# Node ranks counted for 128 consecutive numbers at a time, over two spans of columns

## The edit

Ranks are counted for node numbers t*128 to t*128+127 in visit t, rather than for the nodes of a sorted tile. The keys lie between two margins of 3072 columns filled with 3e38, so that a span of 3072 columns before and one behind the own 128 can be taken at any t. Keys before count if at most mine, keys behind if less, and the own 128 in two short passes, with a triangle for ties. The ranks are stored to memory by node number, and the dense layer starts with 25 indirect DMAs that fetch them into `info`. The key is no longer carried in `info`.

```diff
 # order_nodes
-            v.wait_ge(sems["keys"], 1)
-            v.tensor_copy(info[:, :, 3].bitcast(F32), key[:]).then_inc(sems["info"], 1)
+            v.memset(info[:, :, 3], 0).then_inc(sems["info"], 1)
 # dense_layer, GpSimd, first instructions
+            for t in range(T):
+                pool.indirect_dma_start(out=kp["info"][:, t, 3:4], out_offset=None, in_=dr["ranks"],
+                                        in_offset=bass.IndirectOffsetOnAxis(ap=kp["info"][:, t, 0:1], axis=0),
+                                        bounds_check=NP - 1, oob_is_err=False).then_inc(sems["ranked"], 16)
...
             root(0)
+            pool.wait_ge(sems["ranked"], 16 * T)
 # relation_layer, queue of SyncE
-            sp.dma_start(key_all[:], on_all(dr["keys"])).then_inc(loaded, 16)
+            sp.dma_start(keys[:, OTHERS:OTHERS + NP], on_all(dr["keys"])).then_inc(loaded, 16)
...
             for b in range(BASES):
                 sp.dma_start(bases[:, b, :, :], halves(io["L1_gnn_bases"][b])).then_inc(loaded, 16)
+            with nc.allow_non_contiguous_dma(reason="one word per node"):
+                sp.dma_start(key_own[:], dr["keys"].rearrange("(t p) -> p t", p=P)).then_inc(ranks_stored, 16)
...
+            sp.wait_ge(ranked, T)
+            with nc.allow_non_contiguous_dma(reason="one word per node"):
+                sp.dma_start(dr["ranks"].rearrange("(t p) a -> p (t a)", p=P), ranks[:]).then_inc(ranks_stored, 16)
+            sp.wait_ge(ranks_stored, 32)
 # relation_layer, VectorE
             def rank_key(st, t, place):
+                first = OTHERS + t * P
+                own = keys[:, bass.ds(first, P)]
                 if place == 0:
-                    st.add(v.tensor_copy(mine[:, 0:1], kp["info"][:, bass.ds(t, 1), 3].bitcast(F32)))
-                    st.do(v.tensor_copy(mine[:, 1:2], kp["info"][:, bass.ds(t, 1), 0]))
-                    st.add(v.tensor_scalar(behind[:], node_all[:], mine[:, 1:2], None, ALU.is_gt))
+                    st.do(v.tensor_copy(mine[:], key_own[:, bass.ds(t, 1)]))
+                    st.add(v.tensor_scalar(junk[:], keys[:, bass.ds(first - OTHERS, OTHERS)], mine[:], 0.0, ALU.is_le,
+                                           ALU.add, accum_out=tally[:, 0:1]))
                 elif place == 1:
-                    st.add(v.tensor_scalar(junk[:], key_all[:], mine[:, 0:1], -1.0, ALU.is_le, ALU.add,
-                                           accum_out=tally[:, 0:1]))
+                    st.wait()
+                    st.add(v.tensor_scalar(junk[:], keys[:, bass.ds(first + P, OTHERS)], mine[:], 0.0, ALU.is_lt,
+                                           ALU.add, accum_out=tally[:, 1:2]))
                 else:
-                    st.do(v.scalar_tensor_tensor(junk[:], key_all[:], mine[:, 0:1], behind[:], ALU.is_equal, ALU.mult,
-                                                 accum_out=tally[:, 1:2]))
-                    st.do(v.tensor_tensor(kp["info"][:, bass.ds(t, 1), 3], tally[:, 0:1], tally[:, 1:2], ALU.subtract))
+                    st.do(v.tensor_scalar(junk[:, 0:P], own, mine[:], 0.0, ALU.is_lt, ALU.add,
+                                          accum_out=tally[:, 2:3]))
+                    st.do(v.scalar_tensor_tensor(junk[:, 0:P], own, mine[:], tri[:], ALU.is_equal, ALU.mult,
+                                                 accum_out=tally[:, 3:4]))
+                    st.do(v.tensor_reduce(mine[:], tally[:], X, ALU.add))
+                    v.tensor_copy(ranks[:, bass.ds(t, 1)], mine[:]).then_inc(ranked, 1)
+                    v.wait_ge(ranked, t + 1)
 # relation_layer, VectorE, ahead of the first visit
+            for part in (keys[:, 0:OTHERS], keys[:, OTHERS + NP:]):
+                v.memset(part, PAST).then_inc(ends_set, 1)
             weigh(0)
+            v.wait_ge(ends_set, 2)
+            v.wait_ge(ranks_stored, 16)
 # behind the last visit
             node_sums(st, T - 1)
-            rank_key(st, T - 1, 0)
-            rank_key(st, T - 1, 1)
             new_rows(st, T - 1)
-            st.wait()
-            rank_key(st, T - 1, 2)
```

More of the change, by code:

```diff
@@ L43 @@
 LOW = -1.0e30
+PAST = 3.0e38
 EPS = 1e-5
@@ L1537, in dense_layer @@
                  "masked", "topped", "weights0", "weights1", "flipped", "kept", "group_sum", "sum_taken",
-                 "new_x", "turned", "xt", "made", "rows_ready", "written0", "written1", "written2", "folded", "based", "variance", "root"]
+                 "new_x", "turned", "xt", "made", "rows_ready", "written0", "written1", "written2", "ranked", "folded", "based", "variance", "root"]
         sems = {n: nc.alloc_semaphore("d_" + n) for n in names}
@@ L1818, in relation_layer @@
     HN, wide = 8, F + 16
+    OTHERS = NP - P
     with ExitStack() as ctx:
@@ L1836, in relation_layer @@
         rows_ready, written, pace, pace_pe = sem("rows_ready"), sem("written"), sem("pace"), sem("pace_pe")
+        ends_set, ranked, ranks_stored = sem("ends_set"), sem("ranked"), sem("ranks_stored")
         sems = {"stats": sem("stats"), "variance": sem("variance"), "root": sem("root")}
@@ L1854, in relation_layer @@
         xt, stage, node = sb("xt", [P, 2, P]), sb("stage", [P, F + HN]), sb("node", [P, 2], I32)
-        key_all, node_all = sb("keyall", [P, NP]), sb("nodeall", [P, NP], I32)
-        behind, junk = sb("behind", [P, NP], BF16), sb("junk", [P, NP], BF16)
-        mine, tally = sb("mine", [P, 2]), sb("tally", [P, 2])
+        keys = sb("keys", [P, OTHERS + NP + OTHERS])
+        key_own, ranks = sb("keyown", [P, T]), sb("ranks", [P, T], I32)
+        junk = sb("junk", [P, OTHERS], BF16)
+        no_i, no, tri = sb("noi", [P, P + 1], I32), sb("no", [P, P + 1]), sb("tri", [P, P])
+        mine, tally = sb("mine", [P, 1]), sb("tally", [P, 4])
         bank = [ctx.enter_context(nc.psum_tensor(f"rel_ps{k}", [P, 512], F32)) for k in range(8)]
@@ L1866, in relation_layer @@
         LOADS = 4 + BASES + 4
-        START, END = 13, 12
+        START, END = 15, 12
         block = ctx.enter_context(nc.Block())
@@ L1898, in _ @@
             nc.gpsimd.iota(node_i[:], [[1, J]], base=0, channel_multiplier=0).then_inc(iota_made, 1)
-            nc.gpsimd.iota(node_all[:], [[1, NP]], base=0, channel_multiplier=0).then_inc(iota_made, 1)
+            nc.gpsimd.iota(no_i[:, 0:P], [[1, P]], base=0, channel_multiplier=0).then_inc(iota_made, 1)
+            nc.gpsimd.iota(no_i[:, P:P + 1], [[0, 1]], base=0, channel_multiplier=1).then_inc(iota_made, 1)
             prime(pool, dr, spares[3], written)
@@ L1945, in _ @@
                 v.memset(rows[b][:], 0.0).then_inc(zeroed, 1)
-            v.wait_ge(iota_made, 4)
+            v.wait_ge(iota_made, 5)
             st.add(v.tensor_scalar(lane_i[:], lane_i[:], 3, None, ALU.logical_shift_right))
@@ L1949, in _ @@
             st.add(v.tensor_copy(node_no[:], node_i[:]))
+            st.add(v.tensor_copy(no[:], no_i[:]))
             st.wait()
+            st.add(v.tensor_scalar(tri[:], no[:, 0:P], no[:, P:P + 1], None, ALU.is_lt))
             st.do(v.tensor_copy(lane[:], lane_i[:]))
@@ L1992, in rank_key @@
             def rank_key(st, t, place):
+                first = OTHERS + t * P
+                own = keys[:, bass.ds(first, P)]
                 if place == 0:
-                    st.add(v.tensor_copy(mine[:, 0:1], kp["info"][:, bass.ds(t, 1), 3].bitcast(F32)))
-                    st.do(v.tensor_copy(mine[:, 1:2], kp["info"][:, bass.ds(t, 1), 0]))
-                    st.add(v.tensor_scalar(behind[:], node_all[:], mine[:, 1:2], None, ALU.is_gt))
+                    st.do(v.tensor_copy(mine[:], key_own[:, bass.ds(t, 1)]))
+                    st.add(v.tensor_scalar(junk[:], keys[:, bass.ds(first - OTHERS, OTHERS)], mine[:], 0.0, ALU.is_le,
+                                           ALU.add, accum_out=tally[:, 0:1]))
                 elif place == 1:
-                    st.add(v.tensor_scalar(junk[:], key_all[:], mine[:, 0:1], -1.0, ALU.is_le, ALU.add,
-                                           accum_out=tally[:, 0:1]))
-                else:
-                    st.do(v.scalar_tensor_tensor(junk[:], key_all[:], mine[:, 0:1], behind[:], ALU.is_equal, ALU.mult,
-                                                 accum_out=tally[:, 1:2]))
-                    st.do(v.tensor_tensor(kp["info"][:, bass.ds(t, 1), 3], tally[:, 0:1], tally[:, 1:2], ALU.subtract))
+                    st.wait()
+                    st.add(v.tensor_scalar(junk[:], keys[:, bass.ds(first + P, OTHERS)], mine[:], 0.0, ALU.is_lt,
+                                           ALU.add, accum_out=tally[:, 1:2]))
+                else:
+                    st.do(v.tensor_scalar(junk[:, 0:P], own, mine[:], 0.0, ALU.is_lt, ALU.add,
[5 more added lines that the diff above has]
+                    v.wait_ge(ranked, t + 1)
             def new_rows(st, t):
                 v.wait_ge(written, 16 + 16 * t)
-                st.add(v.tensor_copy(node[:, 0:1], mine[:, 1:2]))
```

(31 more changed lines are left out.)

## The program it belongs to

```python
deg = segment_sum(ones, src)                       # out-degree of each node
perm = argsort(deg + deg_noise, stable=True)       # ties: lower node number first
inv = argsort(perm)                                # inv[n] is the rank of node n
y = mamba(x[perm])                                 # scan in that order
h_attn = layernorm(x + y[inv])
```

```python
weight = einsum('rb,bio->rio', w_comp, bases)      # 32 relations from 8 bases
msg = einsum('ni,rio->nro', h, weight)[src, rel_type] * norm
out = relu(segment_sum(msg, dst))
```

## The kernel as it stood

| what | before |
|---|---|
| median of 3 runs | 8123.95 us |
| the profiled execution, its own time | 8146.61 us |
| its span | 8144.6 us |
| PE busy | 3958.1 us (49%) |
| DVE (VectorE) busy | 4947.5 us (61%) |
| ACT (ScalarE) busy | 1504.1 us (18%) |
| POOL (GpSimd) busy | 4389.8 us (54%) |
| DMA queue of the indirect DMAs | 560.96 MB, 25.0% of 16 engines |
| relation layer | from 2290 us to about 3850 us |
| dense layer | from 5332 us |

### Profiler output for the unedited kernel

One profiled execution on the slowest core, in us unless ns is written; L12 is line 12 of the kernel. 1 busy time (PEld: TensorE's weight loads), 2 busy tenths in 40 slices (PEclk: granted clock), 3 DMA queues, 4 the chain that ended last, 5 costly groups with the idle time before them and its releaser, 6 DMA issues. The chain is left out here.

```text
span 8144.6 us, 76536 instructions
## 1 busy us (share of the span) xinstructions
PE 3958.1 (49%) x18736; PEld 3148.7 (39%) x18737; DVE 4947.5 (61%) x9133; ACT 1504.1 (18%) x3223; POOL 4389.8 (54%) x4182
## 2 busy tenths in 40 slices
PE   3465444444446666666011122279544454555556
PEld 2243333333345555655010011158433444444434
DVE  7576777787732333333677777778444565666656
ACT  4122111111100001111000000035212232332222
POOL 0501666666656666774666666639545545444421
PEclk7777777776777777777555555579766777777778
DMA  2335455555422222221233333233223332233210
GB/s 82 80 97 161 129 156 146 142 161 154 132 71 77 76 71 69 83 76 44 76 85 85 79 84 85 67 115 130 70 72 87 90 91 80 88 94 90 78 34 13
DMA packets 488357, 753.17 MB, mean 92 GB/s; under 512 B 266096, under 2 KB 341434, under 8 KB 481325
## 3 DMA queue, kind: packets, MB, share of 16 engines
q0 software_dynamic: 221280, 560.96, 25.0%
q10 hardware_dynamic: 72136, 118.30, 4.1%
q1 hardware_dynamic: 194816, 72.51, 3.7%
HBM read 744.81 MB, written 87.48 MB: 102 GB/s over the span
## 5 line engine op out<-in xcount | busy, mean ns | idle before, releaser
L2377 POOL DMA_INDIRECT m_rows<-scratch_gat,m_index x928 | 926.6, 998 | 1046.4 <-DVE m_work L2667 715.6
L1913 POOL DMA_INDIRECT rel_rows<-scratch_x,rel_index x928 | 1008.0, 1086 | 482.7 <-issue 273.0
L1021 POOL DMA_INDIRECT conv_rows<-scratch_kv,conv_index x928 | 931.1, 1003 | 512.4 <-issue 291.2
L1021 POOL DMA_INDIRECT gat_rows<-scratch_gat,gat_index x928 | 928.7, 1001 | 448.1 <-issue 291.3
L1297 PE MATMUL conv_ps<-conv_work,k_ident 128*128 128x264 f32 x1856 | 679.9, 543 | 836.0 <-DVE conv_work L1097 559.7
L1297 PEld LDWEIGHTS conv_ps<-conv_work,k_ident 128*128 128x128 f32 x1856 | 507.5, 280 | 1008.1 <-issue 876.3
L2178 PE MATMUL rel_ps<-rel_factor,rel_rows 128*128 128x128 f32 x3712 | 610.6, 333 | 171.8 <-DMA rel_rows<-scratch_x,rel_index 82.0
L2178 PEld LDWEIGHTS rel_ps<-rel_factor,rel_rows 128*128 128x128 f32 x3712 | 575.3, 244 | 200.2 <-issue 121.7
L2439 PE MATMUL m_ps<-m_work,k_ident 128*128 128x256 f32 x1664 | 497.3, 465 | 317.4 <-DVE m_acc L2683 194.3
L2439 PEld LDWEIGHTS m_ps<-m_work,k_ident 128*128 128x128 f32 x1664 | 388.3, 240 | 415.2 <-DVE m_acc L2683 209.1
L724 PE MATMUL gat_ps<-k_ident,gat_cur 128*128 128x128 f32 x50 | 17.2, 448 | 1004.6 <-DVE gat_cur L1149 526.4
(11 more groups left out here) (532 smaller groups left out, 9027.4 us busy)
## 6 DMA issues: line engine op xcount, KB each, us to landing
m_bc<-scratch_bc ACTq DMA_DIRECT2D x25, 2048.0 KB
scratch_pairs<-c_logs ACTq DMA_DIRECT2D x25, 1600.0 KB
d_pairs<-scratch_pairs SPq DMA_DIRECT2D x25, 1600.0 KB
conv_rows<-scratch_kv,conv_index POOLq DMA_INDIRECT x928
rel_rows<-scratch_x,rel_index POOLq DMA_INDIRECT x928
gat_rows<-scratch_gat,gat_index POOLq DMA_INDIRECT x928
m_rows<-scratch_gat,m_index POOLq DMA_INDIRECT x928
scratch_runs<-e_runs_sb ACTq DMA_DIRECT2D x1, 6453.1 KB
```

Of the source, the lines that this page charges most:

```text
L1021: pool.indirect_dma_start(out=rows[b][:, s, :], out_offset=None, in_=table, in_offset=bass.IndirectOffsetOnAxis(ap=index[b][:, s:s + 1], a ...
L1913: pool.indirect_dma_start(out=rows[b][:, g, :], out_offset=None, in_=dr["x1"], in_offset=bass.IndirectOffsetOnAxis(ap=index[b][:, g:g + 1] ...
L2377: pool.indirect_dma_start(out=rows[b][:, s, :], out_offset=None, in_=dr["gat3"], in_offset=bass.IndirectOffsetOnAxis(ap=index[b][:, s:s + ...
```

## Measured

Change in run time: +0.3%.

The kernel after took 8163.86 us (median of 42 runs, 8117.32 to 8209.49) beside 8137.41 us for the kernel before (42 runs, 8106.48 to 8184.43): ratio 1.003, 95% interval 1.0017 to 1.0043, or 24 us slower with 14 to 35 as the bounds. The profiled execution of after took 8162.2 us by its span.

A forecast was written before the change was run, and what follows sets the result against it. The prediction took GpSimd's gathers to bound the relation layer. Its terms, 48 + 5 - 8 - 1 = 44 us off, gave 8124 to 8080 us, range 8035 to 8120 us.

The forecast's parts named there:

- The gathers bound the work: Relation layer: 928 gathers limit it while VectorE often idles; 77 us of stretching, about 48 us saved over 24 tiles.
- Both long passes ahead of the hand-over of the second index list: Relation loop: second index comes 1.2 us later, GpSimd waits, about 2 of 4.3 us a tile remain gained.
- 0 to 2 us: Dense layer's start: 25 one-word gathers hold GpSimd 33 us, but cost only 0 to 2 us.
- The last tile: -5.4 us.: Outside the relation loop: the last tile's rows no longer wait for two passes, saving 5.4 us.
- The start: +8 us, mostly hidden under the first gathers.: Before the first tile: two memsets, a load of 3200 single words and a rank add 8 us, mostly under 24 gathers.
- The way in which it might end slower: Later second index and slow word loads outweigh freed gathers: 24 x 1.2 + 15 = 44 us, 8168 us; chance 0.03 slower.
- Its other 15 us: In the slower case's sum of 44 us, the 15 us added to 24 x 1.2 for slow word loads.

## Review

### Why the prediction was wrong

The prediction was 8080 us, 44 us faster; measured were 24 us slower (14 to 35). The two costs that the traces show are these: **the 25 fetches at the start of the dense layer, 15 us, and the longer relation layer, 10 us net** (mean of two profiles each: 1594.5 against 1584.7 us; its loop over the tiles, from the first to the last row sum, 15.5 us longer, its end 5 to 6 us shorter). Together 25 us.

- *"The gathers bound the work" in the relation layer, so 77 us of stretched gathers were worth up to 77 and, after a wait, 48 us.* This step failed. What it said of the stretching was right: the comparison and the tied-key pass on VectorE stretched the gathers, and with those gone a gather fell from 1086 to 998 ns and GpSimd's gather time by 82 us. But GpSimd's idle time before gathers rose by 99 us, from 483 to 582, and the loop became longer. The gathers were the limit only in part: before, 42 of 107 chunks of eight gathers began on TensorE within 0.6 us of their rows' landing, and after, 15, with a median of 5.4 us in place of 1.2. Once the gathers were shorter, the rows lay ready and TensorE came to them late. Of each visit one stretch got longer, from VectorE taking up the sums of the tile before (the row sum) to the copy of that tile's transposed rows; the rest of the visits got 21 us shorter in all, not 48. With every counting pass left out, VectorE had 213 us less to do in the loop and GpSimd 82 us less, and the loop fell by 33 us only, from 1429.6 to 1396.2. TensorE's busy share hides this: it shows as busy 954 of 1430 us, yet in a visit where the normalised rows were ready at 2786.88 us the copy of their transposes started at 2790.71, 3.3 us later than the modelled end of TensorE's work.

- *Both long passes ahead of the hand-over of the second index list make that index 1.2 us later, and GpSimd waits for it.* Right in kind: it came 1.4 us later in the visits shown, and GpSimd's waits for an index rose from 90 to 177 us. What was left out is the other thing behind those passes: the normalised rows of the tile before. The pass ahead of them grew from a comparison of 1.9 us to a count of 3.4, so the rows came 1.4 us later (9.26 us after the row sum; 7.85 before, 3120.00 less 3112.15 us). That is 34 us over 24 visits, and the copy of the transposed rows, which waits for TensorE, started 36.5 us later in all. This outweighed the 21 us gained elsewhere and made the loop 15.5 us longer. With the second pass of the kernel after moved behind the rows and the index, the loop took 1409.0 us, 34 less than after and 19 less than before; 26 of the 34 came back between row sum and transposed rows.

- *"0 to 2 us" for the fetches in the dense layer, since the first sum needs GpSimd's base only at 5400 us.* Wrong by nearly the whole of the cost. GpSimd's own work could wait, but a chain of VectorE and TensorE that runs beside the fetches and shares no data with them got longer. It opened the layer in 31.2 us before and 43.1 after; without the fetches it took 31.4, and with 25 fetches put into the kernel before 43.8. The whole layer took 453.9 to 454.7 us in three kernels with such fetches and 439.3 to 439.8 in three without. The prediction looked for the cost in the queue of the engine that got the work and not in its neighbours.

- *The last tile: -5.4 us.* Right: from the last row sum to the end of the last scatter 13.2 us before and 8.1 after.

- *The start: +8 us, mostly hidden under the first gathers.* Hidden wholly: 134.6 us to the first row sum in both kernels, so the 8 us that the sum counted in full were not there.

- *The way in which it might end slower* (later index and slow word loads outweigh the freed gathers) named the right place, the order of the passes, but only one of the two waits. Its other 15 us stood for slow loads of single words: the one at the start cost nothing, and the fetches in the dense layer, for which the sum had 0 to 2 us, cost as much. It got 3 in 100 for over 1% slower; the time it gave, 44 us slower, was too large.

### What to carry to other kernels

An engine whose instructions get shorter gains only if it is the one waited for; ask where its idle time would go, and don't trust TensorE's busy share, since its modelled ends can lie microseconds before the real ones. The test is to see whether work that hangs on its queue starts when its input is ready, or later. When an operation in an in-order queue grows, list everything behind it up to the next wait: here the hand-over of an index was counted, and the rows that TensorE waits for, one line earlier, were not. And work put on an idle engine beside a tight chain of small hand-overs between two others has to be priced by what it does to that chain.

### What the runs showed of the hardware

VectorE's kind of pass decides whether a gather issued at the same time is stretched: inside a comparison of 3200 int32 it took 2.49 us and inside a pass with two tensor inputs 3.81 us, inside a counting pass with a scalar operand and an accumulator 1.00 us; with only the last kind left among the long passes, all 928 averaged 998 ns and none took over 1.10 us. The Trainium skill ("SBUF — State Buffer", section Who interferes with whom) says that the form of `tensor_scalar` that also writes out its accumulator does not enter a mode that contends with GpSimd; the 1.00 us agrees.

25 indirect DMAs issued by GpSimd lengthened a chain of diagonal matrices and matmuls on VectorE and TensorE by 12 us in three profiles and by 16 in a fourth (43.1, 43.6 and 43.8 us; 47.3 with 16 words each) against four without (31.2, 31.3 and twice 31.4). The whole layer was 15 us longer with fetches of 128 words (453.9 to 454.7 us against 439.3 to 439.8). The granted clock was 0.50 in this stretch before and after, so the clock is not the cause. The Trainium skill ("SBUF — State Buffer", section SBUF: two separate sides) states that engine ports and DMA ports are disjoint and that on the engine side only the port pair shared by VectorE and GpSimd causes contention. What was lengthened here is VectorE's wait for TensorE's product, 1.6 to 1.8 us in place of 0.5, and no run here shows by what way.
